# Casting the output weights to bf16 in DRAM during the gate stage of a recurrent block

**Trace summary.** The page is one execution under the profiler, slowest core; times in us unless marked ns, Lnnn a source line. Parts: engine busy times, 40 slices in busy tenths (PEclk is TensorE's granted clock), DMA queues, the critical chain, the costliest instruction groups (busy, mean ns, idle before and its releaser), DMA issues.

```text
span 1981.0 us, 23796 instructions; the slowest of 8 cores (1967.2 to 1981.0 us)
## 1 busy us (share of the span) xinstructions
PE 1883.8 (95%) x8886; PEld 861.3 (43%) x8886; DVE 1052.9 (53%) x1212; ACT 770.4 (39%) x706; POOL 167.2 (8%) x285
## 2 busy tenths in 40 slices
PE   0589999999999999999999999999998999999998
PEld 0234444444444444444444444444443444444443
DVE  6765661554551122036556566666565656675554
ACT  4688774323232111123665665655661000101110
POOL 2001110000001242000000000000010000000000
PEclk9999999999999999999999999999998999999999
DMA  9567544654456988513334334234249897657763
GB/s 301 204 165 212 165 144 98 110 91 83 77 85 96 191 164 181 101 54 74 74 86 107 68 88 91 61 89 84 63 117 274 201 214 220 193 136 255 217 189 117
DMA packets 135954, 274.56 MB, mean 139 GB/s; under 512 B 69280, under 2 KB 73504, under 8 KB 123552
## 3 DMA queue, kind: packets, MB, share of 16 engines
q0 software_dynamic: 35056, 182.99, 40.8%
q1 hardware_dynamic: 100784, 90.04, 15.9%
HBM read 233.67 MB, written 98.57 MB: 168 GB/s over the span
## 4 chain that ended last, share of the span: by engine, by line
PE 89%; DMA 5%; ACT 2%; DVE 2%; issue 1%; POOL 1%; another core or an unknown queue 0%; DVEq 0%; ACTq 0%; POOLq 0%
PE pp L865 28%; PE pp L801 28%; PE pp L878 13%; PE pp L738 9%; PE pp L689 9%; DMA wf<-WfT 2%; PE pp L816 2%; DMA wo<-WO 1%; DMA wr<-s_w 1%; PE pp L758 1%; DMA x<-xN 0%; DMA s_x<-x 0%; ACT wq L1024 0%; POOL wf L549 0%; DVE wf L1366 0%
## 5 line engine op out<-in xcount | busy, mean ns | idle before, releaser
L801 PE MATMUL pp<-znT,wp 128*128 128x512 bf16 x2560 | 552.9, 379 | 0.0
L801 PEld LDWEIGHTS pp<-znT,wp 128*128 128x128 bf16 x2560 | 250.4, 98 | 301.6
L689 PE MATMUL pp<-wq,xqT 128*128 128x512 fp8e4 x1024 | 226.9, 383 | 3.5 <-ACT wq L1024 2.9
L865 PE MATMUL pp<-u,gs 128*128 128x512 bf16 x760 | 170.1, 379 | 2.1 <-DVE pp L1513 2.1
L865 PE MATMUL pp<-u,wgt 128*128 128x512 bf16 x760 | 170.2, 379 | 0.0
L865 PE MATMUL pp<-tu,gs 128*128 128x512 bf16 x760 | 170.2, 379 | 0.0
L1414 DVE SCALAR_TENSOR_TENSOR uacc<-rin,vecs,uacc 128x2048 f32<-128x2048 f32 x40 | 94.1, 2352 | 137.4 <-ACT uacc L1064 135.3
L689 PEld LDWEIGHTS pp<-wq,xqT 128*128 128x128 bf16 x1024 | 100.3, 99 | 123.6 <-issue 8.5
L878 PE MATMUL pp<-wo,gatA 128*128 128x512 bf16 x640 | 142.9, 387 | 9.4 <-DMA wo<-WO 6.8
L878 PE MATMUL pp<-wo,gatB 128*128 128x512 bf16 x640 | 138.6, 379 | 0.0
L1071 ACT ACTIVATE lst<-pp,vecs 128x1024 bf16<-128x1024 f32 x40 | 44.5, 1113 | 220.8 <-PE pp L801 220.8
(11 more groups left out here) (151 smaller groups left out, 2005.9 us busy)
## 6 DMA issues: line engine op xcount, KB each, us to landing
wp<-WP POOLq DMA_DIRECT2D x40, 512.0 KB, 7.8
wgt<-WG POOLq DMA_DIRECT2D x20, 960.0 KB, 10.5
x<-xN POOLq DMA_DIRECT2D x16, 1024.0 KB, 6.8
wf<-WfT POOLq DMA_DIRECT2D x16, 1024.0 KB, 35.5
s_x<-x POOLq DMA_DIRECT2D x16, 1024.0 KB, 5.5
s_x<-vbo POOLq DMA_DIRECT2D x16, 1024.0 KB, 14.3
xs<-s_x SPq DMA_DIRECT2D x64, 256.0 KB, 6.3
s_x<-xs SPq DMA_DIRECT2D x64, 256.0 KB, 4.2
```

Of the source, the lines that this page charges most:

```text
L689: return pe.matmul(p[:, q * 512:(q + 1) * 512], M.xqT[0][j % len(M.xqT[0])][:, c * 128:(c + 1) * 128], M.wqh[h][c][:, q * 512:(q + 1) * 51 ...
L801: mm = pe.matmul(M.pr[n % 4][:, q * 512:(q + 1) * 512], M.wp[b % 4][:, i * 128:(i + 1) * 128], M.znT[:, o:o + 512], start=(i == 0), stop=( ...
L865: mm = pe.matmul(slot[:, k:k + 512], left[:, o + c * 128:o + (c + 1) * 128], right, start=(fresh and c == 0), stop=(c == 9), skip_group_ch ...
```

**Starting point.**

| | us |
|---|---|
| median of 3 runs | 1982.53 (1982.12 to 1982.8) |
| the profiled execution, its own time | 1982.74 |
| span of its slowest core (core 7) in the profile | 1981.0 |
| spans of the eight cores | 1967.2 to 1981.0 |
| TensorE matmul busy | 1883.8 (95%) |
| VectorE busy | 1052.9 (53%) |
| ScalarE busy | 770.4 (39%) |
| software DMA queue (GpSimd's), share of 16 engines' span | 40.8% |
| hardware DMA queues, the same | 15.9% |

**Task.**

```python
left  = gelu(xn @ Wl + bl)                      # [2048, 2560]
u     = causal_conv4(xn @ Wr + br)              # [2048, 2560]
r     = sigmoid(u @ Wa + ba)                    # gates
i     = sigmoid(u @ Wi + bi)
log_a = -8 * softplus(-lam) * r
a     = exp(log_a)
h     = scan(h = a*h + sqrt(1 - exp(2*log_a)) * (i*u))
x     = x + (left * h) @ Wo + bo                # Wo: [2560, 2048]
```

**Patch.** Sixteen transfers from DRAM to DRAM, one after each of the weight loads of gate blocks 2 to 17, read a quarter of a column block of `WO` (128 x 2560 f32, 1280 KB) and write it as bf16 (640 KB) into a new DRAM tensor `s_wo`. They go on GpSimd's queue. GpSimd waits for all sixteen after the loop. All loads of the output weights then read `s_wo`, bf16 to bf16; tiles, order and sizes on the chip stay.

```diff
+    M.s_wo = dt("s_wo", [4, 128, 10240], BF16, kind="ExternalOutput").ap()
...
+    S.wo_cast = sem("wo_cast")
...
         load_wx(b)
+        if b < 18:
+            k, o = (b - 2) // 4, (b - 2) % 4 * 2560
+            po.dma_start(out=M.s_wo[k][:, o:o + 2560], in_=M.WO[k][:, o:o + 2560]).then_inc(S.wo_cast, 16)
+    po.wait_ge(S.wo_cast, 256)
...
-    po.dma_start(out=M.wo0[0][:], in_=M.WO[0][:, 0:5120]).then_inc(S.wo0_ga_in[0], 16)
+    po.dma_start(out=M.wo0[0][:], in_=M.s_wo[0][:, 0:5120]).then_inc(S.wo0_ga_in[0], 16)
...
-    po.dma_start(out=M.wo0[1][:, 1280:5120], in_=M.WO[0][:, 6400:10240]).then_inc(S.wo0_ga_in[1], 16)
+    po.dma_start(out=M.wo0[1][:, 1280:5120], in_=M.s_wo[0][:, 6400:10240]).then_inc(S.wo0_ga_in[1], 16)
...
-    po.dma_start(out=M.wo0[1][:, 0:1280], in_=M.WO[0][:, 5120:6400]).then_inc(S.wo0_ga_in[1], 16)
+    po.dma_start(out=M.wo0[1][:, 0:1280], in_=M.s_wo[0][:, 5120:6400]).then_inc(S.wo0_ga_in[1], 16)
...
-            po.dma_start(out=M.wo[k][:, o], in_=M.WO[k][:, o]).then_inc(S.wo_in[k], 16)
+            po.dma_start(out=M.wo[k][:, o], in_=M.s_wo[k][:, o]).then_inc(S.wo_in[k], 16)
```

More of the change, by code:

```diff
@@ L334, in allocate @@
     S.g_out = sem("g_out")
-    S.wo_in = sems("wo_in", 4)
+    S.wo_in = [None] + sems("wo_in", 3)
+    S.wo_cast = sem("wo_cast")
     S.xs_in = sems("xs_in", NXS)
```

**Estimate beforehand.** TensorE bounds the kernel; gatA's wait of 2.6 us, 4 to 5 us of the last weights' wait and 2 to 3 us of clock, less 1 to 2 us for gatB, give -8 us: 1974.5 us, range 1967 to 1984.

**Outcome.** The edit saved 0.52% of the run time.

The changed kernel takes 1973.65 us (median of 10 runs) where the kernel before takes 1982.81 us in the same runs: 9.2 us or 0.5% less. The ratio is 0.9948, interval 0.9937 to 0.9958. The medians are over all executions, the ratios over those in which no half of the chip ran at a lower clock (eight of the changed kernel's ten, with a median of 1973.4 us against 1982.8 us). In the profiled execution the cores' spans are 1960.2 to 1972.4 us, 1965.6 us on average; before they were 1967.2 to 1981.0 us, 1974.3 us on average. So the average core won 8.7 us.

A forecast was written before the change was run, and what follows sets the result against it.

The forecast's parts named there:

- the change acts at the start of the output projection: Just behind the gate stage, DMA is saturated and TensorE idles at a lower clock; at most 14 us can be won.
- the wait for gatA: At the start of the output projection, TensorE's 2.6 us idle time for gatA should go.
- the last weights: In the output projection, of 6.8 us idle for the last piece of wo0, some 4 to 5 us should go.
- the clock gives back 2 to 3 us: In the gatA products, the lower clock costs about 5 us, of which some 2 to 3 should go.
- gatB would become the next limit: In the output projection, gatB's big load lands near 1521 us, about when TensorE asks; gives back 1 to 2 us.
- the casts are hidden in the gate stage: Each cast takes 10 to 17 us, once per block of some 31 us, behind its loads; TensorE should not see them.
- The strongest way to the other side: In the gate stage, casts over 25 us delay weights a microsecond or more in 16 blocks; ends near 1992 us.
- a transfer which casts costs by the bytes it reads: In the DMA queue, the first column block reads 2.6 MB less, about 9 us of saturated DMA at 273 GB/s.

**Why the prediction was right, and where one step of it was not.**

The main cause of the measured 9.2 us is the first column block of the output weights. Loaded as bf16, it puts 2.6 MB less of reading into a DMA queue that is full exactly when TensorE passes from the gates to the output projection. With block 0 alone cast ahead the kernel took 1974.3 us (ratio 0.9944), with blocks 1 to 3 alone 1983.03 us (0.9991, no difference), and with all casts made and none used 1983.71 us (0.9994, no difference).

1. That the change acts at the start of the output projection, and only there: right. From the last gate product to the last product with gatA the mean core went from 218.0 to 209.2 us, 8.8 us, and its span fell by 8.7 us; what differs before and behind this stretch (+1.5 and -1.1 us) is not put down to the change.

2. That the wait for gatA (2.6 us on core 7) goes and that 4 to 5 of the 6.8 us for the last weights go: nearly right. On core 7 the two went from 9.4 to 3.3 us, 6.1 where 6.6 to 7.6 was forecast; on the mean of the cores from 8.2 to 1.5 us, 6.7. The part forecast for the weights was a little too large: on core 7 it was 3.5 us.

3. That the clock gives back 2 to 3 us: right, 2.7 us on core 7 (busy time of the gatA products 142.9 to 140.2 us) and 2.1 us on the mean of the cores. The products behind a long wait last up to 634 ns where 379 is usual. In the changed kernel the two cores with the longest waits (5.4 and 3.3 us) have such slower products (383 and 382 ns on average), the other six have none. On core 7 of the kernel before, TensorE stood still ahead of the last weights, and the granted clock was 0.50 from 1514 to 1518 us, the lower of its two levels, and 1.00 again behind. The Trainium skill, page "TensorE: Matmul & The Clock Gate", Part 1, has the clock at one of two levels, 1.2 or 2.4 GHz, and lower after an idle time; the granted clocks of 0.50 and 1.00 here agree. So a wait taken away is worth about a third more than itself in this place: 6.7 us of waiting came with 2.1 us of clock.

4. That gatB would become the next limit and give back 1 to 2 us: wrong, and this is the step that failed. No core waits for gatB. Two errors lay in it. Its landing near 1521 us was taken as just about when TensorE asks for it, but the first product with gatB stood at 1535.1 us before, so even 9 us earlier there were 5 us of slack. And gatB's landing was left where it was, though it stands behind the same weights in the same queue: its load took 22.7 us instead of 33.2 on core 7 and landed near 1511 us, where the first product with it now starts at 1526.2. The small pieces of gatB issued last were in by 1521 us, still 5 us ahead of it. That the forecast of 8 us was still close to 9.2 is in part luck, as this miss and the one in point 2 go in opposite directions: without the give-back the sum is 9 to 10, and 8.8 was measured on the mean core.

5. That the casts are hidden in the gate stage: right. TensorE was busy for all of 540 us with them, the DMA share rose from 0.36 to 0.50, and the next block's weights landed after 12.3 instead of 10.4 us on core 7 (14.1 instead of 11.1 on core 4), which TensorE never saw. A cast was estimated at 10 to 17 us and took 7.0 to 11.7 us by core, on most of them less than the estimate.

6. The strongest way to the other side, casts so long that the weights behind them come late: it did not happen. It wanted casts of over 25 us, and the longest median was 11.7.

7. That a transfer which casts costs by the bytes it reads: borne out for the loads, not shown as a general rule. The last piece of wo0 landed 8.0 us sooner on the mean core (25.2 to 17.2), and 2.6 MB in 8.0 us is 328 GB/s. A second reading agrees: from 1420 to 1720 us on core 7 GpSimd's queue landed 29.17 MB in both kernels, in nearly as many packets (6640 and 6576), but its packets took 41.8% of 16 engines' time before and 30.7% after. That is 33 us less for the 10.5 MB less that all four blocks read, 315 GB/s, about what the full queue moves when its transfers do not cast (313 GB/s). So the bytes read account for the difference, and these figures leave little for the cast itself; no run casts without also reading twice as much, so it is not shown to be nothing. When each bf16 load of block 0 got a DRAM-to-DRAM copy of its size ahead of it, with no cast, the kernel took 1992.01 us: transfers that do not cast hold up the queue too, and a copy within DRAM costs more than what it reads.

Core 7 won 12.3 us, more than the mean. Of it 9.1 us lie in the stretch above, and 3.3 us behind the last gatA product: the wait for `wr` at the start of the last feed-forward, and the lower clock behind it, were smaller in this execution. Those loads are the same in both kernels. This wait also varied from 0 to 3.2 us between the cores of the kernel with block 0 alone cast, and the kernel with all casts made and none used had as short a last part as the changed one, so I take this part for chance. On the other side, one core of the changed kernel (core 3, one of the two slowest with 1972.4 us) had lost some 10 us in the first feed-forward and waited for nothing at the start of the output projection; with block 0 alone cast the slowest core (1972.7 us) was such a one too. Removing the waits that are left would not have made these two faster.

**What to carry to other kernels.**

Look for the stretch in which the DMA engines are full and TensorE waits, and ask what in the queue there could have been made smaller in a stretch where they are not; casting weights to their final type ahead of time moves bytes from the one to the other. Only the bytes ahead of the wait count: here a quarter of the casts gave all of the gain, and the other twelve can be left out. Before naming the next limit, read when its data is needed as well as when it lands, and remember that it may stand in the same queue and come earlier too.

**What the runs showed of the hardware.**

The bytes that the profile gives for DMA are those that land, not those that are read. The first load of wo0 stands with 1280.0 KB in the kernel before, where it reads 2560 KB of f32, and with 1280.0 KB in the changed one, where it reads as much as it writes; and the queue's 29.17 MB from 1420 to 1720 us are the same in both. So a full queue shows fewer GB/s when its transfers cast. On core 7 from 1480 to 1515 us, before and then after:

```profile
1480.00:1515.00 35.00, 26.00 (x112) 11.14 (x110) 13.37 (x11) 13.85 (x13) 8.05 (x13) 0.93 1.01 284
```

```profile
1480.00:1515.00 35.00, 31.72 (x142) 13.91 (x140) 16.90 (x17) 13.90 (x13) 5.95 (x10) 0.95 1.01 313
```

Both are at a share of 1.01. Before, at least 1.3 MB of what landed (the last two pieces of wo0) had been read as 2.6 MB; these 1.3 MB over 35 us are 37 GB/s, and 284 + 37 = 321 GB/s with the casting loads counted by what they read, close to the 313 of after. A piece of block 1 that was under way at the end of the stretch would add some more. The prediction divided bytes read by 273 GB/s of bytes landed, which gave about 9 us of queue time; by 313 to 321 GB/s it is 8.2 to 8.4, and the last piece came 8.0 us sooner. The Trainium skill, page "DMA: Bandwidth & Descriptors", section "Specifications", gives about 358 GB/s as HBM's limit for one core; over 35 us both kernels stay below it, though the kernel before shows 381 GB/s for the 4 us from 1514 to 1518. The same page, section "Issuing engines are not separate DMA queues", has all transfers on the same 16 engines whichever engine issues them; the trace agrees: the loads of `xs`, which SyncE issues and which did not change, took a median of 5.4 us from 1420 to 1720 us on core 7 where they took 7.0. The unchanged loads of gatA and gatB came 7 and 10 us sooner, but they share GpSimd's queue with the changed ones.
